# Two edge operations moved from VectorE to GpSimd, the update gate put in SBUF, and three engines' loops written out

**Profile.** The page is one execution under the profiler, slowest core; times in us unless marked ns, Lnnn a source line. Parts: engine busy times, 40 slices in busy tenths (PEclk is TensorE's granted clock), DMA queues, the critical chain, the costliest instruction groups (busy, mean ns, idle before and its releaser), DMA issues. The chain is left out here.

```text
span 980.3 us, 14520 instructions
## 1 busy us (share of the span) xinstructions
PE 818.5 (84%) x3801; PEld 503.0 (51%) x3801; DVE 867.2 (88%) x1771; ACT 774.5 (79%) x1602; POOL 630.9 (64%) x604
## 2 busy tenths in 40 slices
PE   1177889999999988999988999988999999999961
PEld 0033555555655645555645555645555655655550
DVE  4869799999999989999989999989999999999861
ACT  1178689889889879889879889879889889889940
POOL 5777046767767775767765767765767777771234
PEclk9999899999999999999999999999999999999996
DMA  4343332533434433433433433433433444352221
GB/s 133 76 140 130 116 115 75 182 123 111 155 121 128 140 122 105 162 121 128 143 123 105 162 121 128 143 123 106 162 122 128 143 137 149 110 180 89 72 86 36
DMA packets 45884, 121.33 MB, mean 124 GB/s; under 512 B 14738, under 2 KB 17752, under 8 KB 39694
## 3 DMA queue, kind: packets, MB, share of 16 engines
q1 hardware_dynamic: 27022, 102.82, 30.1%
q0 software_dynamic: 18816, 18.07, 7.7%
HBM read 82.23 MB, written 39.85 MB: 125 GB/s over the span
## 5 line engine op out<-in xcount | busy, mean ns | idle before, releaser
L440 POOL DMA_INDIRECT XG<-in_x,GIDX x392 | 403.6, 1030 | 218.7 <-issue 111.7
L1171 PE MATMUL GATE<-HT,DW 128*128 128x512 f32 x784 | 373.8, 613 | 40.6 <-ACT HT L953 35.2
L445 POOL DMA_INDIRECT out<-RES,FIRST_SIDX x196 | 223.1, 1138 | 112.5 <-issue 59.2
L953 ACT ACTIVATE XN<-X,SHIFT,RSTD 128x64 f32<-128x64 f32 x784 | 269.9, 432 | 0.6
L1171 PEld LDWEIGHTS GATE<-HT,DW 128*128 128x128 f32 x784 | 137.9, 193 | 202.2 <-issue 99.5
L953 ACT ACTIVATE NN<-U,DB 128x512 f32<-128x512 f32 x98 | 70.8, 722 | 91.2 <-DVE U L601 90.7
L1232 PE MATMUL EP<-SW,HOT 128*128 128x256 f32 x392 | 101.1, 380 | 0.0
L546 DVE BATCH_NORM_STATS2 STATS<-X 128x6 f32<-128x128 f32 x392 | 85.8, 284 | 10.3 <-DMA X<-in_x 10.3
L592 DVE SCALAR_TENSOR_TENSOR T<-GATE,DB,SR 128x512 f32<-128x512 f32 x98 | 73.0, 745 | 21.2 <-ACT SR L953 14.6
L1232 PEld LDWEIGHTS EP<-SW,HOT 128*128 128x128 f32 x392 | 75.3, 192 | 13.8 <-issue 0.2
L1213 PE MATMUL EP<-ROWP,MST 128*128 128x128 f32 x392 | 77.3, 279 | 5.2 <-DVE MX L645 3.8
(11 more groups left out here) (170 smaller groups left out, 1340.7 us busy)
## 6 DMA issues: line engine op xcount, KB each, us to landing
SEG<-seg_rows SPq DMA_DIRECT2D x25, 1536.0 KB, 6.7
X<-in_x SPq DMA_DIRECT2D x24, 1024.0 KB
out<-OUT SPq DMA_DIRECT2D x24, 1024.0 KB, 5.2
parked<-RES SPq DMA_DIRECT2D x25, 256.0 KB
XG<-in_x,GIDX POOLq DMA_INDIRECT x392
out<-RES,FIRST_SIDX POOLq DMA_INDIRECT x196, 2.2
ATT<-attr_rows SPq DMA_DIRECT2D x75, 30.0 KB
attr_rows<-X SPq DMA_DIRECT2D x1, 750.0 KB
```

The lines of the kernel that those rows point to most:

```text
L440: pool.indirect_dma_start(XG[b.slot][:, t, w, :], None, x, bass.IndirectOffsetOnAxis(GIDX[:, at:at + 1], 0)).then_inc(gathered[b.slot], 16)
L445: pool.indirect_dma_start(out, bass.IndirectOffsetOnAxis(index[:, at + t:at + t + 1], 0), results[:, t, :], None, bounds_check=bound, oob_ ...
L953: return act.activation(out_, in_, func, **kw)
L1171: mm(GATE[:, g, :], DW[:, g, :], HT[c % 2][:, :], start=True, stop=True).then_inc(q["gates_done"], 1)
```

**Timings so far.**

- time, median of 3 runs: 983.67 us (981.91 to 984.31)
- the profiled execution's own time: 981.95 us
- its span: 980.3 us, mean granted clock 0.982
- VectorE (DVE): 867.2 us busy, 88%, 1771 instructions
- TensorE (PE): 818.5 us busy, 84%, 3801 instructions
- ScalarE (ACT): 774.5 us busy, 79%, 1602 instructions
- GpSimd (POOL): 630.9 us busy, 64%, 604 instructions
- gathers, L440: 392 transfers, 403.6 us busy, 1030 ns each
- scatters, L445: 196 transfers, 223.1 us busy, 1138 ns each

**Reference program.**

```python
x = x + _L0_gnn_ref(jnp.maximum(_layernorm(x, axis=-1), 0.0), edge_index, edge_attr_4, ...)   # x: (100000, 64)
# _L0_gnn_ref, called with the normalised rows as x:
m = x @ weight[0]
x_i = m[dst] * ew
x_j = m[src] * ew
h = jnp.concatenate([x_i, x_j, ea], axis=-1) @ W_pre + b_pre          # 25000 edges, sorted by dst
mean = jax.ops.segment_sum(h, dst, n_nodes) / deg
mn = jnp.where(has, jax.ops.segment_min(h, dst, n_nodes), 0.0)
mx = jnp.where(has, jax.ops.segment_max(h, dst, n_nodes), 0.0)
std = jnp.sqrt(jax.nn.relu(mean_sq - mean * mean) + 1e-05)
out = jnp.concatenate([m, o_id, o_amp, o_att], axis=-1) @ W_post + b_post
gi = out @ W_ih.T + b_ih
gh = x @ W_hh.T + b_hh
r = jax.nn.sigmoid(i_r + h_r)
z = jax.nn.sigmoid(i_z + h_z)
n = jnp.tanh(i_n + r * h_n)
return (1.0 - z) * n + z * x
```

**Modification.**

- The centring of the gathered edges (`EC = XG - mean`, 128x1024 f32) and the residual add (`RES = DG + XG`, 128x512 f32) leave VectorE's stream and are done by GpSimd, in between its transfers: the add at the start of its step, ahead of the gathers, the centring between the scatters and the second part of the gathers. At the start of the kernel the centring of block 0 stands ahead of the gathers of block 1.
- The sigmoid of the update gate z is written to a new SBUF buffer (SZ, two of them) and no longer back into its PSUM bank, and VectorE reads it there. The gates are made in the order r, z, h_n, i_n, and ScalarE takes r and z one behind the other.
- The copy of the edge coefficients (COEF) goes; VectorE reads the table itself. That goes with the loops of VectorE, ScalarE and TensorE written out.
- The sum scan signals by itself. The order of work within a step is another on VectorE, ScalarE and TensorE; the statistics of the next edge block stand at the start of VectorE's step.

```diff
@@ -51,7 +51,7 @@
 PARTS = 3
 SLOTS = 4
 AR = 5
-PER_STEP = 15
+PER_STEP = 12
 assert LAST_TILES == TH
 assert LAST_START <= STRIDE * (BLOCKS - 1) < NODES and EDGES <= EDGES_PADDED
 
...
@@ -159,6 +159,7 @@
         OUT = sb("OUT", [P, GROUPS, C])
         HT = [sb(f"HT{i}", [P, 512]) for i in range(2)]
         SR = [sb(f"SR{i}", [P, 512]) for i in range(2)]
+        SZ = [sb(f"SZ{i}", [P, 512]) for i in range(2)]
         T = sb("T", [P, 512])
         U = [sb(f"U{i}", [P, 512]) for i in range(2)]
         NN = [sb(f"NN{i}", [P, 512]) for i in range(2)]
...
@@ -177,7 +178,6 @@
         RW = sb("RW", [P, TILES, 2])
         V = sb("V", [P, TILES, 2 * C])
         HO = [sb(f"HO{i}", [P, TILES, 2 * C]) for i in range(2)]
-        COEF = [sb(f"COEF{i}", [P, TILES, 2]) for i in range(2)]
         VTS = sb("VTS", [P, EB])
         H = sb("H", [P, EB])
         SEG = sb("SEG", [P, 3, EB])
...
@@ -440,6 +440,24 @@
                         pool.indirect_dma_start(XG[b.slot][:, t, w, :], None, x,
                                                 bass.IndirectOffsetOnAxis(GIDX[:, at:at + 1], 0)).then_inc(gathered[b.slot], 16)
 
+            def finish(b, tiles=TILES):
+
+                t = slice(0, tiles)
+                pool.wait_ge(q["mix_done"], b.times(1, 1))
+                if b.off > 1:
+                    pool.wait_ge(scattered[b.par], b.next(-2).pair(16 * TILES))
+                    pool.wait_ge(q["parked_rows"], b.times(16, -16))
+                pool.tensor_tensor(RES[b.par][:, t, :], DG[:, t, :], XG[b.slot][:, t, 0, :], ALU.add)\
+                    .then_inc(q["res_done"], 1)
+
+            def centre_edges(b):
+
+                pool.wait_ge(q["edge_stats_done"], b.times(1, 1))
+                wait(pool, q["h_kept"], b.times(1))
+                t = slice(0, tiles_of(b))
+                pool.tensor_tensor(EC[:, t, :, :], XG[b.slot][:, t, :, :], spread(MEAN[:, PAIRS:PAIRS + t.stop, :], C), ALU.subtract)\
+                    .then_inc(q["ec_ready"], 1)
+
             def rows_to_out(index, at, results, done, tiles=TILES):
                 for t in range(tiles):
                     pool.indirect_dma_start(
...
@@ -454,6 +472,8 @@
             def step(i):
 
                 ends, more = i.off >= 2, i.off + 2 < BLOCKS
+                if ends:
+                    finish(i.next(-2))
                 if more:
                     gather(i.next(2), 0)
                 if i.off == 2:
@@ -461,18 +481,23 @@
                     pool.wait_ge(q["any_late"], 1)
                 if ends:
                     scatter(i.next(-2))
+                if i.off + 1 < BLOCKS:
+                    centre_edges(i.next())
                 if more:
                     gather(i.next(2), 1)
 
             first = At(None, 0)
             gather(first, 0)
             gather(first, 1)
+            centre_edges(first)
             gather(first.next(), 0)
             gather(first.next(), 1)
             for k in range(BLOCKS):
                 step(At(None, k))
             before_last, last = At(None, BLOCKS - 2), At(None, BLOCKS - 1)
+            finish(before_last)
             scatter(before_last, final=True)
+            finish(last, LAST_TILES)
             scatter(last, final=True, tiles=LAST_TILES)
             any_late = pool.value_load(LATE[0:1, BLOCKS:BLOCKS + 1], min_val=0, max_val=1)
             pool.wait_ge(q["parked_rows"], 16 * BLOCKS)
...
-                wait(dve, q["h_kept"], b.times(1))
-                t = slice(0, tiles_of(b))
-                making("ec", tt(EC[:, t, :, :], XG[b.slot][:, t, :, :], spread(MEAN[:, PAIRS:PAIRS + t.stop, :], C), ALU.subtract))
-
             def row_stats(b, c):
                 if c >= chunks_of(b):
                     return
@@ -558,19 +576,15 @@
                 stt(SHIFT[:, :].rearrange("p (k w) -> p k w", w=2), MEAN[:, 0:PAIRS, :], -1.0,
                     RSTD[:, 0:E0].rearrange("p (k w) -> p k w", w=2), ALU.mult, ALU.mult).then_inc(q["shift_ready"], 1)
 
-            def coefficients(b):
-                at = b.times(TILES)
-                at = at if isinstance(at, int) else dve.snap(at)
-                making("coef", ts(COEF[b.par][:, :, :], COEFS[:, bass.ds(at, TILES), :], 1.0, None, ALU.mult))
-
             def weights(b):
-                after("coef", "rstd")
+                after("rstd")
                 rs = RSTD[:, E0:E1].rearrange("p (t w) -> p t w", w=2)
-                making("rw", tt(RW[:, :, :], rs, spread(COEF[b.par][:, :, 1], 2), ALU.mult))
+                making("rw", tt(RW[:, :, :], rs, spread(COEFS[:, TILES * b.off:TILES * b.off + TILES, 1], 2), ALU.mult))
 
             def weighted(b):
 
-                after("rw", "ec")
+                after("rw")
+                dve.wait_ge(q["ec_ready"], b.times(1, 1))
...
@@ -588,16 +602,16 @@
                     return
 
                 dve.wait_ge(q["sig_r"], i.times(CHUNKS, c + 1))
-                dve.wait_ge(q["gates_done"], i.times(4 * CHUNKS, 4 * c + 2))
+                dve.wait_ge(q["gates_done"], i.times(4 * CHUNKS, 4 * c + 3))
                 making("t", stt(T[:, :], GATE[:, 2, :], DB[:, 2:3], SR[c % 2][:, :], ALU.add, ALU.mult))
 
             def input_n(i, c):
                 if c >= chunks_of(i):
                     return
 
+                dve.wait_ge(q["gates_done"], i.times(4 * CHUNKS, 4 * c + 4))
+                wait(dve, q["tanh_d"], i.times(CHUNKS, c - 1))
                 after("t")
-                dve.wait_ge(q["gates_done"], i.times(4 * CHUNKS, 4 * c + 3))
-                wait(dve, q["tanh_d"], i.times(CHUNKS, c - 1))
                 tt(U[c % 2][:, :], T[:, :], GATE[:, 3, :], ALU.add).then_inc(q["t_u"], 1)
 
 
@@ -607,14 +621,14 @@
 
                 dve.wait_ge(q["sig_z"], i.times(CHUNKS, c + 1))
                 wait(dve, q["to_done"], i.times(CHUNKS, c - 1))
-                tt(ZH[c % 2][:, :], HT[c % 2][:, :], GATE[:, 1, :], ALU.mult)
+                tt(ZH[c % 2][:, :], HT[c % 2][:, :], SZ[c % 2][:, :], ALU.mult)
 
             def take_new(i, c):
                 if c >= chunks_of(i):
                     return
 
                 dve.wait_ge(q["tanh_d"], i.times(CHUNKS, c + 1))
-                stt(ZN[c % 2][:, :], GATE[:, 1, :], 1.0, NN[c % 2][:, :], ALU.subtract, ALU.mult, reverse0=True)\
+                stt(ZN[c % 2][:, :], SZ[c % 2][:, :], 1.0, NN[c % 2][:, :], ALU.subtract, ALU.mult, reverse0=True)\
                     .then_inc(q["y_ready"], 1)
 
             def add_x(i, c):
...
@@ -635,13 +649,15 @@
                 cols = slice(HALF * h, HALF * h + HALF)
                 dve.wait_ge(q["qk_evac"], i.times(2, h + 1))
                 dve.wait_ge(q["seg_loaded"], i.times(16, 16))
-                wait(dve, q["scan_done"], i.times(2, h))
+                wait(dve, q["sums_scanned"], i.times(2, h))
                 wait(dve, q["o_done"], i.next(-1).times(1))
                 first = h == 0 and i.j is None and i.off == 0
                 before = EB - 1 if h == 0 else HALF - 1
                 s0 = 0.0 if first else S[:, before:before + 1]
                 m0 = -BIG if first else MX[i.par if h else 1 - i.par][:, before:before + 1]
-                dve.tensor_tensor_scan(S[:, cols], KEEP_B[:, cols], H[:, cols], s0, ALU.mult, ALU.add)
+                dve.tensor_tensor_scan(S[:, cols], KEEP_B[:, cols], H[:, cols], s0, ALU.mult, ALU.add)\
+                    .then_inc(q["sums_scanned"], 1)
+                wait(dve, q["scan_done"], i.times(2, h))
                 dve.tensor_tensor_scan(MX[i.par][:, cols], CAP_B[:, cols], EP[:, cols], m0, ALU.min, ALU.max)\
                     .then_inc(q["scan_done"], 1)
 
...
@@ -693,16 +709,9 @@
 
             def edge_mix_plus(b, tiles=TILES):
                 t = slice(0, tiles)
+                wait(dve, q["res_done"], b.times(1))
                 after("dg")
-                making("dg", tt(DG[:, t, :], DG[:, t, :], NG[:, t, :], ALU.add))
-
-            def edge_residual(b, tiles=TILES):
-                t = slice(0, tiles)
-                if b.j is not None or b.off > 1:
-                    dve.wait_ge(scattered[b.par], b.next(-2).pair(16 * TILES))
-                    dve.wait_ge(q["parked_rows"], b.times(16, -16))
-                after("dg")
-                tt(RES[b.par][:, t, :], DG[:, t, :], XG[b.slot][:, t, 0, :], ALU.add).then_inc(q["res_done"], 1)
+                tt(DG[:, t, :], DG[:, t, :], NG[:, t, :], ALU.add).then_inc(q["mix_done"], 1)
 
             def step(i, new=True, old=True):
...
@@ -713,66 +722,63 @@
                 input_n(i, 0)
                 if old:
                     add_x(p, 3)
-                keep_old(i, 0)
-                take_new(i, 0)
-                scan(i, 0)
-                scan(i, 1)
-                keep_h(i)
-                reset_n(i, 1)
                 if new:
                     edge_stats(n)
+                keep_old(i, 0)
+                scan(i, 0)
+                take_new(i, 0)
+                scan(i, 1)
+                reset_n(i, 1)
+                keep_h(i)
```

(151 more changed lines are left out.)

**Outcome.** Run time went up by 3.4%.

| | median, us | runs | ratio to before, 95% interval |
|---|---|---|---|
| before | 983.58 | 981.91 to 984.31 | |
| after | 1017.15 | 1013.63 to 1019.42 | 1.0338 [1.0312, 1.0364] |

The account below looks back on a forecast made before the run. VectorE was taken to bound the kernel at 36.2 us a step, with GpSimd becoming pacer at 35.4 us. 983.7 - 18 (steps) - 1 (loops, z in SBUF) + 3 (ends) = 968 us, between 950 and 988.

Parts of the forecast that it names:

- VectorE sets the pace, at 36.2 us a step: VectorE's stream bounds the kernel before at 36.2 us a step; the change takes out 2.1 us, leaving 34.1 us.
- The written-out loops are worth 1 us: Loops written out and z in SBUF together shorten waits lying mostly beside the bound, worth 1 us in all.
- GpSimd becomes the pacer, its adds cost 3.3 us, its step is 35.4 us: GpSimd's 32.6 us of transfers plus two moved operations make it the pacer, gaining 0.8 us a step, 18 us over 23 steps.
- z in SBUF only shortens waits: z in SBUF, like the written-out loops, shortens waits mostly beside the bound; both share a 1 us gain.
- The order of work costs nothing: The new order of work within a step got no term of its own in the forecast sum.
- Strongest way to a slower kernel: GpSimd's operations cost 4.7 us and hold VectorE up, or earlier statistics wait for gathers: 37.3 us a step, 1012 us; slower 0.15.
- The ends give back 3 us: At the kernel's ends, block 1's gathers start later and the last add runs on GpSimd, losing about 3 us.

**Why the prediction was wrong.**

The prediction was 968 us (950 to 988) for a change that took the kernel from 983.58 to 1017.15 us, ratio 1.0338 [1.0312, 1.0364].

**The main cause of the measured outcome is the new order of work; a second loss of the same size lies under it and keeps either repair from showing.** With the loops written out and z in SBUF, four kernels differ in two things:

| z in SBUF | edge operations on VectorE | on GpSimd |
|---|---|---|
| old order of steps and gates | 962.5 us | 1003.65 us |
| new order | 1004.65 us | 1017.15 us (the change) |

The lower row also has what goes with the new order: no copy of the edge coefficients, and a sum scan that signals by itself. The new order alone costs 42 us, the two edge operations on GpSimd alone 41 us, both together 55 us. In the changed kernel the new order sets the pace: its common step is 37.41 us with the edge work on GpSimd and 37.39 us without, and GpSimd stands still 1.1 us a step for the sum DG that its add needs (17.2 us in 15 waits between 205 and 840 us). z in SBUF alone costs 2 us (960.5 to 962.5), and the written-out loops gave back 23 us (983 to 960.5). Taken in this order, -23 + 2 + 42 + 12.5 = 34 us; with the edge work ahead of the order, the same 34 us would read -23 + 2 + 41 + 13.5.

Step by step:

1. *VectorE sets the pace, at 36.2 us a step.* Half right. The prediction took it from VectorE's adds of blocks 0 and 22. The figure was an average over unlike steps: 35.2 us where the code was written out, and 39.5 us at the loop tops. With the loops alone written out the common step took 35.20 us, VectorE busy 34.1 us of it.

2. *The written-out loops are worth 1 us.* Wrong by a factor of over 20: 983 to 960.5 us. This was the largest gain of the change, and the prediction booked it, hidden in the 36.2 us, to the moved work.

3. *GpSimd becomes the pacer, its adds cost 3.3 us, its step is 35.4 us.* Right in mechanism and size for that part by itself: with the old order and z in PSUM the adds took 1.95 and 1.29 us (3.2 us), and GpSimd filled steps of 35.63 us. The conclusion was wrong: against VectorE's true 35.20 us it is a loss of 0.4 us a step. The kernel with the loops written out and the edge work moved, in the old order and with z in PSUM, took 973 us, 12.5 us slower than with the loops alone. In the changed kernel the smaller add took 1.63 us instead of 1.29. The Trainium skill (GPSIMD Engine Reference, Elementwise — side-by-side cycle accounting) has an add of 2048 elements at about twice VectorE's time (1.96); here the centring, of 1024, took 1.95 us against 1.22, 1.6 times, and the add of 512 1.29 us against 0.69, 1.9 times.

4. *z in SBUF only shortens waits.* Wrong together with step 3. In PSUM, z left VectorE's ZH and ZN one SBUF input each; in SBUF they have two. An operation of that kind and GpSimd's work hold each other up. In the changed kernel:

```profile
501.89 2.51 DVE L631 SCALAR_TENSOR_TENSOR ZN<-SZ,NN 128x512 f32<-128x512 f32 x1
501.90 1.95 POOL L458 TENSOR_TENSOR EC<-XG,STATS 128x1024 f32<-128x1024 f32 x1
```

   ZN needs 0.69 us; it ended 0.55 us behind GpSimd's centring. The transfers pay as well: in the old order and with the edge work on GpSimd, which leaves GpSimd no room, moving z alone to SBUF lengthened a gather from 996 to 1096 ns on average and took the kernel from 973 to 1003.65 us; with the edge work on VectorE it took it from 960.5 to 962.5 us. Part of the lengthening is a shift in time: the scaling V, which reads two SBUF tiles in either kernel, then starts together with a gather, and that gather takes 2.01 us instead of 1.36. The Trainium skill (SBUF — State Buffer, Who interferes with whom) says that a VectorE instruction with two SBUF inputs contends with a GpSimd instruction that reads SBUF, and one with at most one such input, outside the 2-port perf modes, does not; the 2.51 us agree. Read ahead of the prediction, it would have made "z in SBUF only shortens waits" doubtful.

5. *The order of work costs nothing.* This is the step that failed most: the reordering was in the diff and got no term, and it costs 42 us by itself. In the new order the common step is 37.41 us, and 37.39 us with the edge work on VectorE, against 35.22 us in the old order with the same content. In one such step of the changed kernel VectorE stands still for three waits (us, times, longest):

```profile
DVE T L606 <- ACT SR L949: 1.7, 2, 1.3
DVE MST L669 <- PE EP L1196: 1.2, 1, 1.2
DVE TG L693 <- ACT RZ L949: 0.9, 1, 0.9
```

   TensorE, which now turns the next chunk's rows ahead of this chunk's gates, waits 2.05 us for ScalarE's copy HT, which empties the bank TIN that it turns them into, and its gates then run slowly:

```profile
630.26 0.63 PE L1142 MATMUL TIN<-ID,XN 128*128 128x128 f32 x4 [2.05 <-ACT HT L949]
630.72 5.29 PE L1153 MATMUL GATE<-HT,DW 128*128 128x512 f32 x8
```

   The granted clock in stretches of 1.5 us at the same place of another step (the second column is TensorE's busy time, the last but two the clock):

```profile
590.51:592.01 1.50, 0.29 (x2) 0.00 (x0) 1.50 (x7) 1.49 (x4) 1.20 (x2) 1.00 0.80 306
592.01:593.51 1.50, 0.66 (x5) 0.69 (x6) 1.50 (x3) 1.46 (x4) 1.20 (x2) 0.96 1.13 350
593.51:595.01 1.50, 1.50 (x3) 0.47 (x3) 1.50 (x2) 1.47 (x4) 1.20 (x2) 0.50 0.86 289
```

   It falls from 2.4 to 1.2 GHz behind 3 us in which TensorE was busy for 0.95 us. In the new order with the edge work on VectorE, steps with the fall take 37.39 us and those without 36.14 us. So 1.25 us of the step go with the clock, and the waits at full clock are 36.14 - 35.22 = 0.9 us. The fall is not what the whole change costs: with two sigmoids of the changed kernel moved ahead of a row scaling, the clock stayed up and the kernel still took 1007.35 us, now at GpSimd's limit of 36.96 us a step.

6. *Strongest way to a slower kernel: GpSimd's adds at 4.7 us, 1012 us.* It held three things: dear adds, adds that hold VectorE up, and late statistics. Close in time, wrong in its price: the adds cost 3.2 us in the old order and 3.6 us in the changed kernel. That they hold VectorE up came true (ZN 852 ns on average instead of 684), through z in SBUF, to which it was not tied.

7. *The ends give back 3 us.* Too small. Ahead of VectorE's scaling V of block 2 the change lost 10 us and behind the last V 6 us. The edge work on GpSimd makes 4.4 and 2.5 us of these: with it back on VectorE, in the new order, the two stretches were shorter by that much, and the 22 steps between them by 0.7 us in all.

**Two faults, each of which hides the other.** Taking the edge work off GpSimd in the changed kernel gave 1004.65 us; the new order kept its steps of 37.39 us. Restoring the order of work on the three engines, gates still in the new order, gave 1015 us, and GpSimd filled steps of 38.34 us (31.17 us busy and 24 gaps of 0.30 us). Restoring the order of the gates too gave 1003.65 us, with GpSimd filling steps of 37.3 us. Each repair alone gains 13.5 us at most; both together gain 55.

**What stays open.** Which part of the new order, gates and small parts included, makes its 42 us. ScalarE's order alone put back gave 1134.7 us, and two of its row scalings put back (edge work on VectorE) 1123.6 us: TensorE's new order needs the scaled rows XN early, and waited 82.8 and 111.0 us for them between 205 and 840 us. TensorE's early turn of the next chunk, ahead of the 2.05 us wait, is the suspect by the trace; it was not tried alone, nor was the gate order with the edge work on VectorE. Why the new gate order costs 11 us with GpSimd full (1003.65 and 1015.08 us) is open as well; GpSimd's gathers take 1158 ns in it instead of 1096.

**What to carry to other kernels.**

Cut the span into steps before you divide it: an average step hides loop tops, and a gain or loss of 1% is then booked to the wrong part. Work moved to another engine is worth the step of the old pacer less the full step of the new one, gaps included, and here that difference was negative, though VectorE lost 1.9 us of work. A changed order is a term of the sum like any other, and where an operand's place changes from PSUM to SBUF, count which operations now read two SBUF operands while GpSimd works. Where two engines are close to the same step, undoing one change alone shows little; undo both before you call either harmless.

**What the runs showed of the hardware.**

- VectorE's operations with two SBUF inputs and GpSimd's adds hold each other up, in both directions. ZN took 2.51 us instead of 0.69, starting together with a centring of 1.95 us; ZH took 2.07 us instead of 0.68, though it had started 0.22 us ahead of GpSimd's add. The add itself took 1.63 us in the changed kernel, where it starts under a ZN, and 1.29 us in the old order with z in PSUM.
- GpSimd's indirect transfers, too, are held by such operations: 2.01 us instead of 0.94 for a gather that started 0.08 us behind a V of 1.23 us. The number of such operations does not settle the cost: with eight more a step the step grew by 1.7 us where GpSimd was full and by 0.02 us where it waited for RES each step.
- A step at the top of VectorE's hardware loop took about 4 us more than its neighbours here (39.5 against 35.6 us), with the granted clock of that step at 0.96.
- An add of GpSimd of 128x512 f32 took 1.29 us where nothing held it, of 128x1024 1.95 us, where VectorE took 0.69 and 1.22 us.
